# Layer weights made by VectorE as quarters land, first layer tile in two halves

**Profile.** The page is one execution under the profiler, slowest core; times in us unless marked ns, Lnnn a source line. Parts: engine busy times, 40 slices in busy tenths (PEclk is TensorE's granted clock), DMA queues, the critical chain, the costliest instruction groups (busy, mean ns, idle before and its releaser), DMA issues.

```text
span 1039.8 us, 13186 instructions
## 1 busy us (share of the span) xinstructions
PE 897.7 (86%) x4141; PEld 690.7 (66%) x4142; DVE 587.8 (57%) x580; ACT 473.8 (46%) x430; POOL 211.9 (20%) x196
## 2 busy tenths in 40 slices
PE   2687499499454798999999999999992999999997
PEld 2454355355343586888888888888881888887785
DVE  7999999999998898490000007000006454455553
ACT  6998999999986121222222222232215112212220
POOL 3000100100000233353222333223202221122200
PEclk8688789699676699999999999999995999999999
DMA  8413524222238278583222224422247244444410
GB/s 235 144 47 146 189 85 154 92 92 104 69 135 332 94 277 305 194 323 134 101 81 101 81 81 161 149 101 81 81 135 254 86 149 149 169 169 169 154 65 40
DMA packets 50504, 148.43 MB, mean 143 GB/s; under 512 B 15600, under 2 KB 15600, under 8 KB 50288
## 3 DMA queue, kind: packets, MB, share of 16 engines
q1 hardware_dynamic: 32480, 82.73, 23.1%
q0 software_dynamic: 12384, 45.98, 12.7%
q10 hardware_dynamic: 5616, 19.41, 4.6%
HBM read 106.32 MB, written 45.45 MB: 146 GB/s over the span
## 4 chain that ended last, share of the span: by engine, by line
PE 64%; DVE 8%; ACT 3%; issue 3%; DMA 1%; DVEq 1%; POOL 0%; POOLq 0%; ACTq 0%
PE main L1261 55%; PE pst L1410 3%; PE psg L1261 3%; DVE wslots L1117 2%; PE pst L1464 1%; DVE qrow L955 1%; DVE wslots L1082 1%; ACT buckets L711 1%; PE psl L1261 1%; DVE buckets L933 1%; ACT buckets L716 1%; DVEq L1112 1%; DMA tin<-q_dram,toku 1%; DMA tin<-y_dram,slotu 1%; DMA y_dram<-yout 0%
## 5 line engine op out<-in xcount | busy, mean ns | idle before, releaser
L1261 PE MATMUL main<-wslots,split 128*128 (+1 forms) x2496 | 589.7, 394 | 4.1 <-DVE wslots L1082 4.0
L1261 PEld LDWEIGHTS main<-wslots,split 128*128 128x128 f32 x2496 | 466.3, 189 | 103.8 <-issue 8.3
L787 ACT COPY yout<-main 128x1024 f32<-128x1024 f32 x36 | 36.5, 1013 | 300.2 <-PE main L1261 300.2
L1261 PE MATMUL main<-raw,stage 128*128 128x512 f32 x288 | 136.8, 632 | 12.1 <-DVE qrow L955 10.6
L1117 DVE CAST wslots<-stage 128x1024 fp32r<-128x1024 f32 x48 | 42.0, 876 | 177.5 <-PE main L1261 175.1
L573 POOL TENSOR_TENSOR split<-gring,split 128x1024 fp32r<-128x1024 f32 x34 | 83.5, 2457 | 253.2 <-ACT gring L781 253.2
L1261 PEld LDWEIGHTS main<-raw,stage 128*128 128x128 f32 x288 | 57.8, 207 | 79.6 <-issue 66.9
L955 DVE COPY_PREDICATED qrow<-mask,buckets 128x2048 f32<-128x2048 uint8 x36 | 90.5, 2515 | 0.4
L1128 DVE TENSOR_TENSOR wslots<-wslots 128x1088 fp32r<-128x1088 f32 x8 | 9.9, 1296 | 133.6 <-ACT wslots L853 133.6
L711 ACT ACTIVATE buckets<-xa,par 128x2048 int32<-128x2048 f32 x40 | 80.6, 2014 | 0.0
L716 ACT ACTIVATE buckets<-buckets,par 128x2048 f32<-128x2048 int32 x40 | 80.0, 2008 | 0.0
(11 more groups left out here) (211 smaller groups left out, 928.8 us busy)
## 6 DMA issues: line engine op xcount, KB each, us to landing
stage<-in_L_ffn_expert_w SPq DMA_DIRECT2D x48, 512.0 KB, 5.2
y_dram<-yout ACTq DMA_DIRECT2D x36, 512.0 KB, 2.6
q_dram<-qrow SPq DMA_DIRECT2D x8, 1024.0 KB, 5.3
raw<-in_L_ffn_expert_w SPq DMA_DIRECT2D x16, 512.0 KB, 5.5
stage<-in_x SPq DMA_DIRECT2D x16, 512.0 KB, 5.1
out<-yout SPq DMA_DIRECT2D x16, 512.0 KB, 2.7
xa<-in_x SPq DMA_DIRECT2D x7, 1024.0 KB, 4.9
m_dram<-mev POOLq DMA_DIRECT2D x8, 544.0 KB, 3.0
```

What stands on the lines that cost most here:

```text
L1261: return nc.tensor.matmul(o, l, r, start=start, stop=stop)
```

**Old kernel.**

- time, median of 3 runs: 1042.86 us (1042.43 to 1043.58)
- profiled execution: its own time, its span: 1041.62 us, 1039.8 us
- TensorE matmul busy: 897.7 us (86%)
- VectorE, ScalarE, GpSimd busy: 587.8, 473.8, 211.9 us
- 780.0 to 795.7 us: TensorE, VectorE, ScalarE busy; DMA share: 0.00, 10.08, 10.11 us; 0.82
- 795.7 to 803.5 us: TensorE busy; granted clock: 3.56 us; 0.50
- 803.5 to 816.6 us: TensorE busy; granted clock: 13.10 us; 0.83
- 840 to 1000 us: TensorE busy; granted clock: 160.00 us; 1.00
- the last two expert tiles' products, from 757.72 us: 22.05 us, 96 matmuls
- loads of the merged weight: six issued from 768.92 to 779.77 us, two from 782.25 to 785.13 us

**Task.**

```python
def _L0_ffn_ref(x, gate_w, expert_w):           
    logits = jnp.einsum('bsh,he->bse', x, gate_w)
    topv, topi = jax.lax.top_k(logits, TOP_K)
    w_e = jnp.einsum('bske,bsk->bse', one_hot(topi, E), softmax(topv))
    return jnp.einsum('bsh,eho,bse->bso', x, expert_w, w_e)

def _L1_cond_ref(x, weight, bias, lora_a_weights, lora_b_weights, scaling_factors, adapter_id):
    base = jnp.einsum('bsi,oi->bso', x, weight) + bias
    low = jnp.einsum('bsi,bri->bsr', x, lora_a_weights[adapter_id])
    delta = jnp.einsum('bsr,bor->bso', low, lora_b_weights[adapter_id])
    return base + scaling_factors[adapter_id][:, None, None] * delta

def _L1_ffn_ref(x, weight, bias, centroids, assignments):
    dots = softmax(x @ centroids.T / TEMPERATURE)
    hits = dots > THRESHOLD
    query_sel = jnp.any(hits, axis=1)
    row_sel = jnp.any(hits, axis=0)[assignments]
    return jnp.where(query_sel[:, None] & row_sel[None, :], x @ weight.T + bias, 0)

x = x + _L0_ffn_ref(_L0_cond_ref(x, ...), gate_w, expert_w)
x = x + _L1_ffn_ref(_L1_cond_ref(x, ...), ...)
```

**Patch.** SyncE starts each block's load as soon as the quarter of the even slot that it overwrites is free: `freeat` gets a column that holds, for each of the four parts, the count of finished parts that the last tile of expert 6 reaches. Four semaphores instead of two keep up to four blocks in flight. VectorE makes the high part as well as the low part, all 8 blocks ahead of the first sum. The first layer tile's second sum, its transposes, the copy of the high part and the subtraction of the low part are each split in two halves of columns; its product starts on the first half. The second tile's transposes go to the accumulator `main[:, 1]` instead of `pst`, after half of the first tile's product. The first pair of tiles is taken out of the loop, and its product waits for the merged weight block by block.

```diff
@@ -48,6 +48,7 @@
 G = 8
 LEVELS = 64
 SCALAR_MASK = (2, 4, 6)
+M_PART = (0, 1, 1, 2, 2, 3, 3, 3)
 PRODUCTS = (1, 2, 3, 5, 6, 8, 9)
 MERGED_EARLY = {3: 0, 4: 2, 5: 3, 6: 5, 7: 6}
 MERGED_LATE = {3: 1, 5: 4}
@@ -168,8 +169,7 @@
         slotu = sb("slotu", [P, 2, NT], U32)
         mt_par = sb("mt_par", [P, MT], I32)
         mt_need = sb("mt_need", [P, MT], I32)
-        freeat = sb("freeat", [P, PARTS, E], I32)
-        fills = sb("fills", [P, 1], I32)
+        freeat = sb("freeat", [P, PARTS, E + 1], I32)
         toku = sb("toku", [P, MT], U32)
 
         spare = stage[:, 2, :]
@@ -290,7 +295,7 @@
         y_store = [sem(f"y_store{i}") for i in range(2)]
         m_hi = sem("m_hi")
         m_lo = sem("m_lo")
-        m_in = [sem(f"m_in{i}") for i in range(2)]
+        m_in = [sem(f"m_in{i}") for i in range(4)]
         xc_in = [sem(f"xc_in{i}") for i in range(2)]
         ga_in = [sem(f"ga_in{i}") for i in range(2)]
         gb_in = [sem(f"gb_in{i}") for i in range(2)]
@@ -453,14 +458,15 @@
             adapter_rows(0)
 
             sp.wait_ge(tables, 1)
-            need = sp.value_load(fills[0:1, 0:1], min_val=1, max_val=PARTS * MT + 1)
-            sp.wait_ge(tile_done, need)
             sp.wait_ge(m_store, 16 * KC)
-
-            for k in range(KC):
-                if k >= 2:
-                    sp.wait_ge(m_in[k % 2], 16 * (k // 2))
-                sp.dma_start(w2part(wf, 1)[:, k, :], m_dram[:, k, :]).then_inc(m_in[k % 2], 16)
+            for k, part in enumerate(M_PART):
+                if k == 0 or part > M_PART[k - 1]:
+                    need = sp.value_load(freeat[0:1, part, E:E + 1], min_val=1, max_val=PARTS * MT + 2)
+                    sp.wait_ge(tile_done, need)
+                    sp.sem_inc(m_room, 1)
+                if k >= 4:
+                    sp.wait_ge(m_in[k % 4], 16)
+                sp.dma_start(w2part(wf, 1)[:, k, :], m_dram[:, k, :]).then_inc(m_in[k % 4], 16)
 
             with sp.Fori(0, NT // 2 - 1) as i:
                 for b in range(2):
@@ -823,7 +829,8 @@
                 act.wait_ge(x1_ready, t + 3)
                 nc.scalar.copy(tile_of(x1, t), gring[:, b, :]).then_inc(x1_kept, 1)
                 act.wait_ge(x1_T, t + 1)
-                nc.scalar.copy(split[:, b, 0, :, :], pst[:, :, :]).then_inc(x1_hi, 1)
+                second = isinstance(t, int) and t == 1
+                nc.scalar.copy(split[:, b, 0, :, :], spread(main[:, 1, :]) if second else pst[:, :, :]).then_inc(x1_hi, 1)
 
             def pair(i, more):
                 act.wait_ge(low_scaled, i + 1)
@@ -848,18 +855,21 @@
                 last.then_inc(heads_ready, 1)
 
 
-            for k in range(KC):
-                act.wait_ge(m_in[k % 2], 16 * (k // 2 + 1))
-                nc.scalar.copy(w2part(wslots, 0)[:, k, :], w2part(wf, 1)[:, k, :]).then_inc(m_hi, 1)
             act.wait_ge(ath_lo, 1)
             adapter_columns(0)
-            high(0, 0)
             act.wait_ge(m_lo, KC)
             for part in range(2):
                 last = nc.scalar.copy(heads_w[:, part, :, 0:CL], w2part(wf, part)[:, :, H:HX])
             last.then_inc(heads_ready, 1)
+            act.wait_ge(first_T, 1)
+            nc.scalar.copy(split[:, 0, 0, 0:KC // 2, :], pst[:, 0:KC // 2, :]).then_inc(first_hi, 1)
+            act.wait_ge(x1_ready, 3)
+            nc.scalar.copy(tile_of(x1, 0), gring[:, 0, :]).then_inc(x1_kept, 1)
+            act.wait_ge(x1_T, 1)
+            nc.scalar.copy(split[:, 0, 0, KC // 2:KC, :], pst[:, KC // 2:KC, :]).then_inc(x1_hi, 1)
             high(1, 1)
-            with act.Fori(0, NT // 2 - 1) as i:
+            pair(0, True)
+            with act.Fori(1, NT // 2 - 1) as i:
                 pair(i, True)
             pair(NT // 2 - 1, False)
 
@@ -1056,10 +1066,9 @@
             chain(V.tensor_reduce(mt_exp[:, :], mt_cmp[:, :, :], axis=AX.X, op=ALU.add))
             V.tensor_scalar(mt_need[:, :], mt_exp[:, :], float(KC), 2.0, ALU.mult, ALU.add)
             V.tensor_copy(used[:, :], ends[:, E - 1:E])
-            V.tensor_scalar(fills[:, :], ends[:, E - 2:E - 1], float(PARTS), 1.0, ALU.mult, ALU.add)
             chain(V.tensor_scalar(sc[:, 0, :], ends, float(PARTS), None, ALU.mult))
             for j in range(PARTS):
-                V.tensor_scalar(freeat[:, j, 2:E], sc[:, 0, 0:E - 2], float(j + 2 - PARTS), 1.0, ALU.add, ALU.max)
+                V.tensor_scalar(freeat[:, j, 2:E + 1], sc[:, 0, 0:E - 1], float(j + 2 - PARTS), 1.0, ALU.add, ALU.max)
             chain(V.tensor_copy(mt_int[:, :], mt_exp[:, :]))
             chain(V.tensor_scalar(mt_int[:, :], mt_int[:, :], 1, None, ALU.bitwise_and))
             chain(V.tensor_copy(mt_exp[:, :], mt_int[:, :]))
@@ -1124,11 +1133,13 @@
 
             def merged(k):
 
+                dve.wait_ge(m_in[k % 4], 16 * (k // 4 + 1))
+                V.tensor_copy(w2part(wslots, 0)[:, k, :], w2part(wf, 1)[:, k, :]).then_inc(m_hi, 1)
                 dve.wait_ge(m_hi, k + 1)
                 V.tensor_tensor(w2part(wslots, 1)[:, k, :], w2part(wf, 1)[:, k, :], w2part(wf, 0)[:, k, :],
                                 ALU.subtract).then_inc(m_lo, 1)
 
-            for k in range(KC // 2 + 2):
+            for k in range(KC):
                 merged(k)
 
 
@@ -1138,23 +1149,40 @@
                 dve.wait_ge(y_store[b], all_of[b])
             dve.sem_inc(pick_seen, 1)
 
-            def total(i, b, t):
+            def weight(n, t):
+                return wts[:, n, t:t + 1] if isinstance(t, int) else wts[:, n, bass.ds(t, 1)]
+
+            def first_term(i, b, t):
 
                 dve.wait_ge(xc_in[b], 16 * i + 16)
                 dve.wait_ge(ga_in[b], 16 * i + 16)
-                at = (lambda n: wts[:, n, t:t + 1]) if isinstance(t, int) else (
-                    lambda n: wts[:, n, bass.ds(t, 1)])
-                chain(V.scalar_tensor_tensor(gring[:, b, :], gring[:, b, :], at(0), stage[:, b, :],
+                chain(V.scalar_tensor_tensor(gring[:, b, :], gring[:, b, :], weight(0, t), stage[:, b, :],
                                              ALU.mult, ALU.add))
-                dve.wait_ge(gb_in[b], 16 * i + 16)
-                dve.sem_inc(pick_seen, 1)
-                V.scalar_tensor_tensor(gring[:, b, :], tin[:, b, :], at(1), gring[:, b, :],
-                                       ALU.mult, ALU.add).then_inc(x1_ready, 1)
+
+            def second_term(i, b, t, at=slice(0, H)):
+
+                if at.start == 0:
+                    dve.wait_ge(gb_in[b], 16 * i + 16)
+                    dve.sem_inc(pick_seen, 1)
+                last = V.scalar_tensor_tensor(gring[:, b, at], tin[:, b, at], weight(1, t), gring[:, b, at],
+                                              ALU.mult, ALU.add)
+                last.then_inc(x1_ready if at.stop == H else first_ready, 1)
+
+            def total(i, b, t):
+                first_term(i, b, t)
+                second_term(i, b, t)
+
+            def low_half(h):
+                at = slice(h * KC // 2, (h + 1) * KC // 2)
+                dve.wait_ge(x1_hi if h else first_hi, 1)
+                V.tensor_tensor(split[:, 0, 1, at, :], pst[:, at, :], splitf[:, 0, 0, at, :],
+                                ALU.subtract).then_inc(x1_lo if h else first_lo, 1)
 
             def low(t, b):
                 dve.wait_ge(x1_hi, t + 1)
-                V.tensor_tensor(split[:, b, 1, :, :], pst[:, :, :], splitf[:, b, 0, :, :],
-                                ALU.subtract).then_inc(x1_lo, 1)
+                second = isinstance(t, int) and t == 1
+                V.tensor_tensor(split[:, b, 1, :, :], main[:, 1, :].rearrange("p (k c) -> p k c", k=KC) if second
+                                else pst[:, :, :], splitf[:, b, 0, :, :], ALU.subtract).then_inc(x1_lo, 1)
 
             def scale(i):
 
@@ -1215,11 +1243,13 @@
                     low(2 * i + 3, 1)
 
             V.memset(cacc[:, :], 0.0)
-            total(0, 0, 0)
-            for k in range(KC // 2 + 2, KC):
-                merged(k)
-            total(0, 1, 1)
-            low(0, 0)
+            first_term(0, 0, 0)
+            second_term(0, 0, 0, slice(0, NB))
+            second_term(0, 0, 0, slice(NB, H))
+            low_half(0)
+            first_term(0, 1, 1)
+            low_half(1)
+            second_term(0, 1, 1)
             low(1, 1)
             chain.turn(0, chain.here(), 0)
             whole(0, True)
@@ -1459,9 +1489,18 @@
 
 
             def turn_x1(t, b):
-                pe.wait_ge(x1_ready, t + 3)
+                begin = isinstance(t, int) and t == 0
+                second = isinstance(t, int) and t == 1
+                if begin:
+                    pe.wait_ge(first_ready, 1)
+                else:
+                    pe.wait_ge(x1_ready, t + 3)
                 for k in range(KC):
-                    last = nc.tensor.transpose(pst[:, k, :], gring[:, b, k * P:(k + 1) * P], ident[:, :])
+                    if begin and k == KC // 2:
+                        last.then_inc(first_T, 1)
```

(27 more changed lines are left out.)

**Predicted.** The prediction took the chain from the last expert store to the first layer product as the bound, with TensorE busy afterwards. Terms -2.3 - 0.3 - 6.4 + 1.5 = -7.5 us gave 1035.4 us, range 1033.0 to 1039.5.

**Outcome.** The kernel now needs 0.74% less time.

The changed kernel takes 1034.51 us (median of 4, 1033.76 to 1036.17), against 1043.22 us for the kernel before (median of 4, 1042.43 to 1044.19). The measured ratio is 0.9926, 95% interval 0.9911 to 0.9941; the quotient of the two medians, 0.9917, lies inside it. That is faster, inside the stated range, and close to the 1035.4 us forecast. The profiled execution took 1033.76 us, the shortest of its four; that of the kernel before took 1041.62 us, less than any of its four.

What follows compares the result with a forecast made beforehand.

Steps and rivals of the forecast that it cites:

- What this stretch gains reaches the end: Between last expert product and first layer product: TensorE is busy without a gap afterwards, so gains or losses reach the end.
- The last store falls from 4.90 to 2.6 us: Last expert tile's store: loads as quarters are over by about 776 us, so it falls to its kind's median, -2.3 us.
- VectorE makes both weight parts during the last expert tile, out of the way of the sums: Last expert tile: VectorE makes both parts of the merged weights there, clear of the sums; no separate size given.
- The gather gives 0.3 us: Gather of the last expert tile's second rows, after the store: may give 0.3 of its 5.31 us.
- From the second sum to the product 3.1 us instead of 9.50: Second weighted sum's start to first layer product: halved sum, transposes, copy, subtraction and hops take 3.1 us, hence -6.4.
- The second tile's transposes cost 1.5 us inside the product: First layer product: the second tile's transposes, formerly ahead, now interrupt it, +1.5 us, between full and half clock.
- The first product loses as much to the low clock as before: First layer product: still starts at a low clock, 12.89 us against about 11 of an expert tile; loss left standing.
- The strongest way to a slower end: First layer product: interrupted, it keeps the low clock throughout, 22 us instead of 12.89, giving about 1044.5 us.

Runs made afterwards that it cites:

- the second execution: The unaltered changed kernel run once more, on the same chip as the kernel with the transposes ahead; ratio to the kernel before 0.9924, median 1034.6 us.

**Why the prediction was right.**

The kernel became 0.74% faster by the measured ratio (0.9926, 0.9911 to 0.9941), with medians of 1043.22 and 1034.51 us. The main cause is that the first layer product starts 14.42 us after the last expert product instead of 24.10: the last store, the issue of the gather and the gather itself take 3.56 us less together, and the way from the second weighted sum to the product takes 6.13 us less. TensorE sets the end from there on (busy for 217.44 of the remaining 223.03 us before, 217.69 of 223.33 after), so the start that is gained reaches the end, less what the product itself grows.

Two groups of links left that chain. With the early loads and VectorE's weight parts alone (early weights, below) the product started after 19.32 us and the kernel took 1038.03 us, beside 1042.28 us for the kernel before; with the new layer start alone it started after 17.96 us and the kernel took 1038.42 us.

Point by point:

- *What this stretch gains reaches the end*: right; 8.80 us less from the last expert product to the end of the first layer product, 8.0 us less span.
- *The last store falls from 4.90 to 2.6 us, because the merged weights' loads no longer run beside it*: right, 2.62 us. With the loads put early and nothing else changed, the store was fast too (the first gather went out 4.68 us after the start of the copy ahead of the store, 6.90 before); with only the layer start changed, and the loads beside the store as before, it took 5.10.
- *VectorE makes both weight parts during the last expert tile, out of the way of the sums*: right in effect. It ran on for 1.76 us behind that tile's product, to 782.04 us, but was done 2.23 us before the store landed, so that no sum waited for it.
- *The gather gives 0.3 us*: it gave 0.46 in one execution (5.31 to 4.85), and took 5.36 in a second one. In the three other kernels with early loads and both parts by VectorE it took 4.90, 5.49 and 5.52 us. The sign is not settled, and 4.85 us is the best of five.
- *From the second sum to the product 3.1 us instead of 9.50*: right in kind, 3.37 us measured; half a copy costs 0.59 us and half a subtraction 0.69, more than half of 1.01 and 1.22. But the prediction priced only the halved links that were left, and the halves give the smaller part of what went. Early weights with the old layer start, which take two subtractions off this piece, brought it to 7.63 us, moving the second tile's transposes into the product to 5.79, the halves to 3.37.
- *The second tile's transposes cost 1.5 us inside the product*: mis-sized, 0.87 us in both executions; they came after the granted clock had risen to 1.00.
- *The first product loses as much to the low clock as before*: 12.89 us for the 48 matmuls in the first execution, as before, but 13.65 in the second, and 13.75 and 13.89 in the two other kernels that put the transposes inside the product. That the first one equals the kernel before to the hundredth is luck. The strongest way to a slower end, a low clock through the whole product, did not come about.
- *Missing from the sum*: the issue of the gathers. Before, GpSimd's first issue took 1.77 us, and 0.95 after, because VectorE no longer subtracts beside it. With the loads alone put early, and with the layer start alone changed, VectorE still subtracted there, and it took 1.60 and 1.57 us; with both parts made early it took 0.95. On the chain, 2.90 us from the store's landing to the second gather's issue became 2.08.

The measured terms are -2.28 (store) - 0.82 (issue) - 0.46 (gather) - 6.13 (sum to product) + 0.87 (transposes inside) = -8.82 us, against a forecast of -7.5. So the terms that were off are the transposes (+1.5 for +0.87), the piece from sum to product (-6.4 for -6.13) and the issue, which was left out. In the second execution the stretch is 7.56 us shorter than before, hardly more than forecast, but the misses cancel there: the issue (-0.84 us) and the transposes (-0.63) against the gather (+0.35), the piece from sum to product (+0.26) and the product's own 48 matmuls (+0.76). So the mechanism held, and the closeness of the number is in part luck.

The moves don't add. Early weights alone and the new start alone shorten the stretch from the last expert product to the end of the first layer product by 6.22 and 4.27 us, both together by 8.80. The difference, 1.69 us, is near the 1.87 us that the way to the product lost with the two subtractions, which either half takes off it. Moving only the transposes into the product, with early weights and the first tile whole, gave 1038.02 us, no gain that could be measured over early weights alone (1038.03, with intervals of 0.2% to either side): the product started 2.4 us earlier but took 3.2 us longer. Halving only, with early weights and the transposes ahead, gave a ratio to before of 0.9967 (0.9953 to 0.9981), no gain over early weights alone either (0.9945, 0.9924 to 0.9966), as the product still waited for the second tile. Both together gave 0.9926 and 0.9924.

The granted clock by stretch shows part of the price; first the kernel with early weights and the old layer start (stretch in us, its length, busy us and instructions of TensorE, its weight loads, VectorE, ScalarE and GpSimd, granted clock, DMA share, GB/s):

```profile
801.70:802.70 1.00, 1.00 (x3) 0.79 (x3) 0.00 (x0) 0.96 (x1) 0.79 (x1) 0.50 0.86 254
802.70:803.70 1.00, 1.00 (x5) 0.75 (x4) 0.92 (x1) 0.05 (x1) 0.18 (x1) 0.97 0.82 242
```

and the kernel with the first tile whole, whose product starts at 797.74 us:

```profile
797.70:799.00 1.30, 1.26 (x3) 1.09 (x4) 1.13 (x1) 0.13 (x1) 1.17 (x2) 0.50 0.00 0
...
802.00:803.00 1.00, 1.00 (x4) 0.71 (x3) 0.00 (x0) 0.00 (x0) 0.00 (x0) 0.50 1.00 377
803.00:804.00 1.00, 1.00 (x5) 0.83 (x4) 0.00 (x0) 0.00 (x0) 0.00 (x0) 0.92 0.63 258
```

In the first the clock goes from 1.2 to 2.4 GHz about 1 us into the product, behind two rounds of transposes; in the second about 5.4 us into it. In the changed kernel it rose about 3.7 us into the product in one execution (product from 794.70 us) and 5.3 in another (from 797.04 us):

```profile
798.00:799.00 1.00, 1.00 (x5) 0.80 (x4) 0.00 (x0) 0.79 (x1) 0.73 (x2) 0.80 0.28 37
```

```profile
802.00:803.00 1.00, 1.00 (x5) 0.81 (x4) 0.00 (x0) 0.00 (x0) 0.85 (x1) 0.82 0.91 315
```

With the transposes inside the product, 3.7 to 5.7 us of it ran at the low clock; behind both rounds of transposes 1.1 to 1.3 us in three kernels, and part of the gained start went back. But the kernel before, too, with two rounds of transposes ahead, had a low clock for 4.2 us of its product:

```profile
808.00:809.00 1.00, 1.00 (x6) 0.83 (x5) 0.85 (x1) 0.00 (x0) 0.77 (x1) 0.98 0.86 303
```

So how much of this belongs to the order of the work and how much to the moment of the execution stays open.

**What to carry to other kernels.**

Where an engine idles between two stages, write down the chain through the gap link by link, and look at what else runs beside each link: a store and an issue on the chain were slowed here by loads and subtractions that were not on it. Splitting the first tile paid here only once nothing else stood between its first half and its use; take the second tile's work off the path in the same change. Don't book an earlier start of a matmul stage after an idle gap in full: here one that came 2.4 us earlier had a product 3.2 us longer, in part for work moved into it and in part because more of it ran at the low clock.

**What the runs showed of the hardware.**

A gather's issue on GpSimd is prolonged by a VectorE instruction with two inputs in SBUF that is already running. In the timeline of the kernel before:

```profile
784.12 7.39 DVE L1128 TENSOR_TENSOR wslots<-wslots 128x1088 fp32r<-128x1088 f32 x6 [133.61 <-ACT wslots L853]
...
786.87 1.77 POOL L610 DMA_INDIRECT gring<-y_dram,slotu  x1 [23.00 <-DMA y_dram<-yout]
788.95 0.94 POOL L610 DMA_INDIRECT tin<-y_dram,slotu  x1 [0.30 <-issue]
...
799.44 1.28 DVE L1151 SCALAR_TENSOR_TENSOR gring<-tin,wts,gring 128x1024 f32<-128x1024 f32 x1 [0.18 <-DVE gring L1147]
...
800.11 1.45 POOL L559 DMA_INDIRECT gring<-y_dram,idx  x1 [0.81 <-POOL idx L556]
```

The issue that begins at 800.11, during the sum, ends 0.84 us after the sum does (801.56 and 800.72). In the kernel after one that begins at 807.37 during a sum ends 0.83 us after it (808.81 and 807.98), while one that begins at 805.24, 0.01 us ahead of a sum, takes its usual 0.96. In the kernel before, the issues at 788.95 and 790.19 too begin within 0.01 us of a subtraction's start (788.94 and 790.19) and take 0.94 us; these two subtractions take 1.33 and 1.32 us for 1.28. The Trainium skill, in "SBUF — State Buffer", section "SBUF: two separate sides", says that VectorE and GpSimd share a pair of ports as an exclusive lock, which the one that starts first keeps for its whole instruction, and that a VectorE instruction with two inputs in SBUF competes for it only with a GpSimd instruction that reads SBUF. The issues here have row numbers in SBUF (`slotu`, `idx`) among their inputs, and these traces agree, with 1.77 and 1.45 us for 0.95.

The moment at which TensorE's clock rises differs between executions of one kernel: the first 24 matmuls of the first layer product took 7.44 us in one execution of the changed kernel and 8.19 in another, with the rise 3.7 and 5.3 us into the product. The Trainium skill, in "TensorE: Matmul & The Clock Gate", section "What's actually happening", says that the count of matmuls at the low clock varies from run to run of the same kernel; these two executions agree.
